# The experts' down product as plain fp32 matmuls, with small blocks in two row groups and three accumulators

### Which function is being tuned?

```python
B, D, F, E, TOP_K = 8, 256, 176, 32, 6      # 8 x 128 tokens
xe = scatter(x2d, expert, position)         # (E, 384, 256)
g = jnp.einsum('ecd,edf->ecf', xe, w_gate)  # w_gate, w_up: (E, 256, 176)
u = jnp.einsum('ecd,edf->ecf', xe, w_up)
ye = jnp.einsum('ecf,efd->ecd', jax.nn.silu(g) * u, w_down)   # w_down: (E, 176, 256)
y = sum over a token's 6 experts of weight * ye
out = x + tanh(g_ffn) * (y + shared_expert(x2d))
```

### Which lines change?

The down product takes its operands as plain fp32, with no high and low parts. The 176 hidden rows are cut into 128 and 48 (`FB`). The block of 48 rows of tile 0 lies in partitions 0 to 47 and that of tile 1 in partitions 64 to 111, and their products are placed in two row groups of the array; the host stores the 48 weight rows twice, zeros between. The hidden tile is 256 wide with zeros behind column 176, and tile 1's second turn starts at column 64, which puts its block at partition 64. VectorE alone copies the turned hidden tile. Both tiles' downs follow the gate/up product of tile 1 and signal together. The host packs gate and up weights into one array, so that an expert's weights are two transfers and not three. There are three accumulators; the last adds go to accumulators 2, 0, 1, and they are loaded in that order.

```diff
-FH = F // 2
+FB = F - P
-ACCS = 2
+ACCS = 3
+SUMMED = [e % ACCS for e in range(E - ACCS, E)]
...
         def load_weights(eng, e, r, done):
-            eng.dma_start(wgu[:, r, :, 0:F], of_expert(w_gate, ...)).then_inc(done, 16)
-            eng.dma_start(wgu[:, r, :, F:2 * F], of_expert(w_up, ...)).then_inc(done, 16)
-            eng.dma_start(wd[:, r, :, :], of_expert(w_down, e, "e (c p) n -> e p c n", p=FH)).then_inc(done, 16)
+            eng.dma_start(wgu[:, r, :, :], of_expert(w_gate_up, e, "e p c f -> e p c f")).then_inc(done, 16)
+            eng.dma_start(wd[:, r, :, :], of_expert(w_down, e, "e p c n -> e p c n")).then_inc(done, 16)
...
TensorE, turn_hidden:
                 for c in range(2):
-                    last = pe.transpose(bank[4 + t][0:FH, c * P:(c + 1) * P], h[:, t, c * FH:(c + 1) * FH], ident)
+                    f0 = c * (P - 64 * t)
+                    last = pe.transpose(bank[4 + t][:, c * P:(c + 1) * P], h[:, t, f0:f0 + P], ident)
...
-            def down(lap, r, t):
-                (waits for the split weights and the split hidden tile)
-                for c in range(2):
-                    last = three_passes(bank[6 + t][:, 0:T],
-                                        (hT_r[:, t, 0, c * P:(c + 1) * P], wd_r[:, r % 2, 0, c, :],
-                                         hT_r[:, t, 1, c * P:(c + 1) * P], wd_r[:, r % 2, 1, c, :]), c == 0, c == 1)
-                last.then_inc(s_y[t], 1)
+            def down(lap, r):
+                e = number(lap, r)
+                pe.wait_ge(s_w_in[r], lap * 32 + 32)
+                for t in range(TILES):
+                    pe.wait_ge(s_hT[t], e + 1)
+                    if static(lap, r) != 0:
+                        pe.wait_ge(s_ys[t], e)
+                    pe.matmul(bank[6 + t][:, 0:T], hT[:, t, 0, :], wd[:, r, 0, :], start=True, stop=False)
+                for t in range(TILES):
+                    rows = slice(64 * t, 64 * t + FB)
+                    last = pe.matmul(bank[6 + t][:, 0:T], hT[rows, t, 1, :], wd[rows, r, 1, :],
+                                     start=False, stop=True, tile_position=(64 * t, 0))
+                last.then_inc(s_y, 1)
...
TensorE, one expert:
                 gate_up(lap, r, 0)
                 if not first:
                     turn_hidden(*prior(lap, r), 1)
-                    down(*prior(lap, r), 0)
                 gate_up(lap, r, 1)
+                if not first:
+                    down(*prior(lap, r))
                 turn_hidden(lap, r, 0)
-                if not first:
-                    down(*prior(lap, r), 1)
...
ScalarE, one expert (hidden_high and down_high are gone):
                 silu(lap, r, 0)
-                if not first:
-                    hidden_high(*prior(lap, r), 1)
                 if not final:
                     gate_up_high(*after(lap, r))
+                silu(lap, r, 1)
                 if not first:
                     scale_y(*prior(lap, r), 0)
-                silu(lap, r, 1)
-                down_high(lap, r)
-                hidden_high(lap, r, 0)
-                if not first:
                     scale_y(*prior(lap, r), 1)
...
VectorE, one expert (down_low and hidden_low are gone):
+            def copy_hidden(lap, r, t):
+                e = number(lap, r)
+                dve.wait_ge(s_hps[t], e + 1)
+                if static(lap, r) != 0:
+                    dve.wait_ge(s_y, e)
+                dve.tensor_copy(hT[:, t, :, :], bank[4 + t][:, 0:2 * P].rearrange("p (c n) -> p c n", c=2)).then_inc(s_hT[t], 1)
...
                 if not final:
                     slots_low(*after(lap, r))
+                if not first:
+                    copy_hidden(*prior(lap, r), 1)
                 hidden(lap, r, 0)
-                if not first:
-                    hidden_low(*prior(lap, r), 1)
                 if not final:
                     gate_up_low(*after(lap, r))
                 hidden(lap, r, 1)
-                down_low(lap, r)
-                hidden_low(lap, r, 0)
                 tokens(lap, r)
+                copy_hidden(lap, r, 0)
...
GpSimd, add_rows:
-                    if static(lap, r) not in (0, 1):
+                    if static(lap, r) not in range(ACCS):
                         pool.wait_ge(s_acc[a], added * 16)
```

More of the change, by code:

```diff
@@ L35 @@
 RING = 6
-ACCS = 2
+ACCS = 3
 FIN_CHUNKS = 4
+SUMMED = [e % ACCS for e in range(E - ACCS, E)]
+ADDED = [len(range(a, E, ACCS)) for a in range(ACCS)]
 GROUPS = [(0, 1), (1, 2), (2, 5), (5, 8)]
@@ L47, with flamingo_block_kernel @@
 VRING = 4
+PARTS = (2 * TILES * KC * P + 2 * KC * 2 * F) + 2 * 2 * 3 * 2 * P + 2 * 2 * KC * 2 * P
 C_IDENT, C_BLOCK, C_TRI, C_IOTA, C_ONES_E, C_ONES_O, C_FLOOR, C_TOKEN, C_CAP, C_EPS, C_END = (
     0, 128, 256, 384, 416, 448, 480, 481, 489, 491, 492)
-def flamingo_block_kernel(nc, x, ctx_kv, ctx_v, g_xattn, g_ffn, wg_router, w_gate, w_up, w_down,
+def flamingo_block_kernel(nc, x, ctx_kv, ctx_v, g_xattn, g_ffn, wg_router, w_gate_up, w_down,
                           ws_gate, ws_up, ws_down, consts, out):
@@ L126, in flamingo_block_kernel @@
         den, att = sb("den", [P, 2, T]), sb("att", [P, 2, T])
-        parts = sb("parts", [P, 31 * T], F32R)
+        h = sb("h", [P, TILES, 2 * P])
+        parts = sb("parts", [P, PARTS], F32R)
         wgu_flat = wgu[:, :, :, :].rearrange("p r c f -> p (r c f)")
@@ L134, in flamingo_block_kernel @@
         wsd, at = carve(wgu_flat, at, 3, T)
-        slot, at = carve(front, 0, RING, TILES, ROW)
+        slot, slots_end = carve(front, 0, RING, TILES, ROW)
         wd, _ = carve(norms, 0, RING, 2, T)
-        wd = wd[0:FH]
         probs_flat = probs[:, :, :, :, :, :].rearrange("p a b c d e -> p (a b c d e)")
@@ L142, in flamingo_block_kernel @@
         sg, at = carve(probs_flat, at, TILES, F)
-        h, at = carve(probs_flat, at, TILES, F)
         ysc, at = carve(probs_flat, at, RING, TILES, T)
-        slotT, hT = sgs[:, 0:T], hs[0:FH, 0:2 * P]
+        hT, at = carve(probs_flat, at, TILES, 2, P)
+        slotT = sgs[:, 0:T]
         per = B // FIN_CHUNKS
-        fin, _ = carve(back, B * T, FIN_CHUNKS, ACCS, per * T)
+        fin = [None] * ACCS
+        fin[SUMMED[1]], at = carve(back, B * T, FIN_CHUNKS, per * T)
+        fin[SUMMED[2]], _ = carve(back, at, FIN_CHUNKS, per * T)
+        fin[SUMMED[0]], _ = carve(front, slots_end, FIN_CHUNKS, per * T)
         slotT_hi, slotT_lo, wgu_r, at = [None] * 2, [None] * 2, [None] * 2, 0
@@ L156, in flamingo_block_kernel @@
             wgu_r[par], at = carve(parts[:, :], at, 2, KC, 2 * F)
[L157 to L160, removed]
         hsT_r, at = carve(parts[:, :], shared_at, 2, 2, 3 * 2 * P)
@@ L203, in flamingo_block_kernel @@
         s_xps, s_xh, s_xl = sem("slots_turned"), sem("slots_high"), sem("slots_low")
-        s_gh, s_gl, s_dh, s_dl = sem("gate_up_w_high"), sem("gate_up_w_low"), sem("down_w_high"), sem("down_w_low")
+        s_gh, s_gl, s_pad = sem("gate_up_w_high"), sem("gate_up_w_low"), sem("hidden_pads")
         s_gu = [sem(f"gate_up{t}") for t in range(TILES)]
@@ L208, in flamingo_block_kernel @@
         s_hps = [sem(f"hidden_turned{t}") for t in range(TILES)]
-        s_hTh = [sem(f"hidden_T_high{t}") for t in range(TILES)]
-        s_hTl = [sem(f"hidden_T_low{t}") for t in range(TILES)]
-        s_y = [sem(f"down{t}") for t in range(TILES)]
+        s_hT = [sem(f"hidden_T{t}") for t in range(TILES)]
+        s_y = sem("down")
         s_ys = [sem(f"y_scaled{t}") for t in range(TILES)]
@@ L219, in flamingo_block_kernel @@
         s_fin = [[sem(f"acc{a}_loaded{c}") for c in range(FIN_CHUNKS)] for a in range(ACCS)]
-        s_part, s_done, s_out = sem("acc0_added"), sem("out_ready"), sem("out_stored")
+        s_part, s_done, s_out = sem("accs_added"), sem("out_ready"), sem("out_stored")
         QK = 3
@@ L261, in load_weights @@
         def load_weights(eng, e, r, done):
-            eng.dma_start(wgu[:, r, :, 0:F], of_expert(w_gate, e, "e (c p) f -> e p c f", p=P)).then_inc(done, 16)
-            eng.dma_start(wgu[:, r, :, F:2 * F], of_expert(w_up, e, "e (c p) f -> e p c f", p=P)).then_inc(done, 16)
-            eng.dma_start(wd[:, r, :, :], of_expert(w_down, e, "e (c p) n -> e p c n", p=FH)).then_inc(done, 16)
+            eng.dma_start(wgu[:, r, :, :], of_expert(w_gate_up, e, "e p c f -> e p c f")).then_inc(done, 16)
+            eng.dma_start(wd[:, r, :, :], of_expert(w_down, e, "e p c n -> e p c n")).then_inc(done, 16)
         def load_slots(eng, e, r, done):
@@ L325, in refill @@
                 e, old = number(lap, r), number(lap - 1, r)
-                sp.wait_ge(s_dh, old + 1)
-                sp.wait_ge(s_dl, old + 1)
+                sp.wait_ge(s_gl, old + 1)
+                sp.wait_ge(s_y, old + 1)
                 load_weights(sp, e, r, s_w_in[r])
@@ L351, in _ @@
             sp.wait_ge(s_y_s, B // 2)
-            for a in range(ACCS):
-                sp.wait_ge(s_acc[a], 16 * TILES * E // ACCS)
+            for a in SUMMED:
```

(83 more changed lines are left out.)

### Where does the old version spend its time?

How to read it: one execution, slowest core, us unless ns; L and a number is a source line. 1 busy time by engine, 2 the same in 40 slices (tenths; PEclk the granted TensorE clock), 3 DMA queues, 4 the chain that set the end, 5 groups by cost and what they waited for, 6 DMA issues and landing times.

```text
span 282.7 us, 7025 instructions
## 1 busy us (share of the span) xinstructions
PE 234.4 (83%) x2090; PEld 196.7 (70%) x2090; DVE 192.9 (68%) x502; ACT 188.1 (67%) x418; POOL 170.9 (60%) x144
## 2 busy tenths in 40 slices
PE   0659988898979389969999999999999999999200
PEld 0134444444548289968999999999999999998200
DVE  3695565736553744367888888888888888886033
ACT  1485766877752563328888888888888888887100
POOL 1355314765777777000866777777778888888800
PEclk9997999999999869999999999999999999999655
DMA  4999999997379833632899999999999999855678
GB/s 156 370 406 422 419 421 420 417 390 263 141 194 343 298 116 141 192 109 55 196 275 251 275 271 276 257 279 267 263 261 274 261 278 276 154 61 70 76 195 270
DMA packets 57204, 71.11 MB, mean 251 GB/s; under 512 B 4736, under 2 KB 51552, under 8 KB 57184
## 3 DMA queue, kind: packets, MB, share of 16 engines
q1 hardware_dynamic: 43712, 52.49, 54.9%
q0 software_dynamic: 11520, 16.26, 29.1%
q10 hardware_dynamic: 1952, 2.10, 2.1%
HBM read 35.45 MB, written 35.39 MB: 251 GB/s over the span
## 4 chain that ended last, share of the span: by engine, by line
PE 75%; DVE 7%; DMA 6%; ACT 5%; issue 3%; POOLq 1%; ACTq 0%; SPq 0%; POOL 0%; DVEq 0%
PE score_ps L444 28%; PE bank L444 19%; PE bank L403 9%; PE score_ps L521 5%; PE bank L554 5%; PE score_ps L383 4%; PE bank L372 3%; DMA acc<-probs,tok_a 2%; DMA front<-in_ctx_dram 2%; ACT probs L641 2%; DVE norms L844 1%; DMA back<-acc 1%; PE bank L424 1%; DVE att L852 1%; ACT den L652 1%
## 5 line engine op out<-in xcount | busy, mean ns | idle before, releaser
L1215 POOL DMA_INDIRECT acc<-probs,tok_a x64 | 105.9, 1654 | 49.5 <-ACT probs L774 27.4
L444 PE MATMUL score_ps<-parts 128*128 128x352 f32 x384 | 74.1, 329 | 0.3 <-issue 0.3
L444 PE MATMUL bank<-parts 88*128 88x256 f32 x384 | 61.1, 295 | 1.0 <-DVE parts L1097 1.0
L444 PEld LDWEIGHTS score_ps<-parts 128*128 128x128 f32 x384 | 60.6, 189 | 0.5 <-issue 0.5
L1184 POOL DMA_INDIRECT slot_rows<-back,dest x48 | 47.9, 999 | 20.8 <-issue 20.8
L444 PEld LDWEIGHTS bank<-parts 88*128 88x128 f32 x384 | 49.5, 190 | 1.6 <-issue 1.5
L641 ACT ACTIVATE probs<-score_ps 128x1024 f32<-128x1024 f32 x32 | 31.0, 1022 | 6.9 <-PE score_ps L383 6.9
L1072 DVE TENSOR_TENSOR parts<-wgu,parts 128x704 fp32r<-128x704 f32 x32 | 28.6, 893 | 7.2 <-ACT parts L736 6.7
L746 ACT ACTIVATE probs<-score_ps 128x176 f32<-128x176 f32 x64 | 20.3, 317 | 18.8 <-PE score_ps L444 18.8
L774 ACT ACTIVATE probs<-bank,front 128x256 f32<-128x256 f32 x64 | 30.2, 472 | 2.3 <-PE bank L444 2.3
L1097 DVE TENSOR_TENSOR parts<-bank,parts 88x256 fp32r<-88x256 f32 x64 | 26.6, 416 | 0.0
(11 more groups left out here) (96 smaller groups left out, 325.6 us busy)
## 6 DMA issues: line engine op xcount, KB each, us to landing
slot_rows<-wgu SPq DMA_DIRECT2D x3, 5120.0 KB, 33.4
front<-slot_rows SPq DMA_DIRECT2D x32, 320.0 KB, 4.1
wgu<-in_L_ffn_w_gate_dram SPq DMA_DIRECT2D x32, 176.0 KB
wgu<-in_L_ffn_w_up_dram SPq DMA_DIRECT2D x32, 176.0 KB
norms<-in_L_ffn_w_down_dram SPq DMA_DIRECT2D x32, 176.0 KB
acc<-wgu SPq DMA_DIRECT2D x2, 1152.0 KB, 39.0
back<-acc SPq DMA_DIRECT2D x8, 256.0 KB, 4.1
vm<-in_ctx_v_dram SPq DMA_DIRECT2D x4, 256.0 KB, 8.9
```

The lines of the kernel that those rows point to most:

```text
L444: mm = pe.matmul(ps, x_part, w_part, start=first and i == 0, stop=last and i == 2)
L1215: pool.indirect_dma_start(out=acc_dram[a][:, :], out_offset=bass.IndirectOffsetOnAxis(ap=tok_a[:, r, t:t + 1], axis=0), in_=ysc[:, r, t, : ...
```

### What were the times without the change?

| | before |
|---|---|
| time, median of 3 | 286.24 us |
| the profiled execution's own time | 284.95 us |
| its span in the trace | 282.7 us |
| TensorE matmul busy | 234.4 us (83%) |
| VectorE busy | 192.9 us (68%) |
| ScalarE busy | 188.1 us (67%) |
| GpSimd busy | 170.9 us (60%) |
| down product, matmuls (384) | 61.1 us |
| gate/up product, matmuls (384) | 74.1 us |
| indirect adds into the accumulators (64) | 105.9 us |

### What happened to the run time?

Change in run time: +2.1%.

The changed kernel took 291.50 us (median of four runs, 290.65 to 292.25), against 286.66 us for the kernel before (four runs, 284.11 to 288.95). The ratio is 1.0213, with a 95% interval of 1.0163 to 1.0262. The kernel is slower, clear of the noise; on which side of 2% it lies stays open. The median is just outside the forecast range of 279 to 291 us.

What follows compares the result with a forecast made beforehand. TensorE was taken to bound the expert loop; a down of 1.35 to 1.55 us against 1.42, with freed gaps, gave -5 to +3 us over 32 experts. Forecast 284.5 us, with 279 to 291 holding it 8 times in 10.

Steps and rivals of the forecast that it cites:

- What bounds the loop: Expert loop: TensorE bounds it, busy 118.65 of 120 us; taking work from ScalarE and VectorE alone frees little.
- freed gaps: Expert loop: small TensorE gaps hidden in the 0.27 us hidden turns, freed at best by some 0.1 us an expert.
- A whole fp32 product: Down product: one whole-array fp32 product of 256 columns takes 0.43 to 0.53 us, an estimate from earlier fp32 records.
- The pair: Down product: the two 48-row blocks in two row groups take about 0.5 us if their halves overlap like the scores.
- The sum: Down product: 1.35 to 1.55 us against 1.42; with freed gaps -0.15 to +0.1 an expert, -5 to +3 over 32.
- The forecast's own way to a slower kernel: Down product: row groups run serially or each fp32 product carries a switch; about 1.75 us, near 296 us in all.
- The accumulators and packed weights: Transfers: the third accumulator's 1 MB clearing and loading fall beside others; packed weights mean fewer packets, and TensorE did not wait for weights.

### Why was the prediction wrong?

The main cause: the pair of 48-row blocks, placed in two row groups between whole-array work, costs 0.78 us an expert where its columns need 0.43. With these blocks left out an expert fell from 4.43 to 3.65 us; with the pair cut into two visits of half the columns it rose to 4.80 us and the kernel to 304.5 us; and with the same blocks as whole-array products, which stream 0.43 us more, it rose by only 0.10, to 4.53 us (295.2 us). That fixed price, 0.35 us, is more than the 0.21 us by which an expert got longer than in the kernel before.

**What bounds the loop: right.** The forecast said that TensorE sets the pace and that relief of VectorE and ScalarE would bring little. From 125 to 245 us they lost 25 and 32 us of busy time, and TensorE kept its 118.7 of 120 us at a granted clock of 1.00. The small gain that was allowed for freed gaps, 0.1 us an expert, did not come from them: gate/up products (0.91 us) and slot turns (0.43) cost what they had cost.

**A whole fp32 product: right, at the low end.** The forecast said 0.43 to 0.53 us for 256 columns. In the kernel with whole-array blocks only, four of them in a row took 1.73 us, 0.43 each, while the three fp32r passes that one replaces took about 0.36 (six in 0.71 us). The Trainium skill, "FP8 and Floating Point Precision", section "TensorE Precision Notes", says that true fp32 makes four passes through the array. The traces come near that: 0.43 us is about 3.6 times the 0.118 us of one fp32r pass of the same width. Two whole products in place of twelve passes gain 0.56 us, but the two 48-row blocks are still to be done, and the gain hangs on their price.

**The pair: the term that failed.** The forecast took about 0.5 us for the pair and nothing for its edges, as half of the 1.00 us in which sixteen fp32 records of small blocks ran in the attention, four blocks at a time. Those sixteen are two sets in one visit (a stretch in which the array works in small blocks). They make four rounds, a round being the blocks that run side by side, and four rounds stream only 4 x 0.215 = 0.86 us. The other 0.14 us is paid once a visit, and halving the 1.00 spread it over two sets; the pair makes a visit of its own. They are also column groups (128 rows by 32 columns of the array). The scores, whose four row groups the forecast named as the model for the overlap, took 1.08 us for the same four rounds, from 62.26 to 63.34 us. And the lone product of 512 columns took 1.06 us, of which 0.86 stream. It stands between two such visits, so the kernel before already showed 0.14 to 0.22 us at the edges of each stretch. Weight loads of the kernel before (L372 is that lone product on the whole array, L403 the column groups, L383 the scores in row groups, L433 whole-array work again):

```profile
60.20 0.30 PEld L372 LDWEIGHTS bank<-norms,cst 128*128 128x128 f32 x2 [0.41 <-issue]
61.26 0.59 PEld L403 LDWEIGHTS bank<-probs,cst 128*32 128x32 f32 x16 [0.76 <-issue]
62.26 0.74 PEld L383 LDWEIGHTS score_ps<-norms 32*128 32x128 f32 x16 [0.41 <-issue]
63.33 0.10 PEld L433 LDWEIGHTS bank<-chosen,tri 128*128 128x128 bf16 x1 [0.33 <-issue]
```

The forecast put this price into the upper bound of the whole products, where none of it fell, and left it out at the pair. In the expert loop the halves of the pair do overlap: 0.63 us from its first record to the next group's, where its four records one after another would need 0.86. But its two rounds take 0.32 and 0.31 us instead of 0.215 each, the last record of the whole products ahead of it 0.10 us more than its like, and the first turn record behind it 0.05 us more, together 0.35 us. The load unit idles 0.33 us ahead of the pair's weights and again ahead of the next turn's, and nowhere else in the expert. The Trainium skill, "TensorEngine Tiling (Array Packing)", section "Key Properties", says that a change of tiling mode drains TensorE. The trace agrees: at the changes read here, in the expert loop and in the attention, the next group's weights go in late and the last records of the group before take about 0.1 us longer, and with the row groups gone from the expert neither is seen.

**The sum.** With 0.43 for each whole product and 0.78 for the pair with its edges, down costs 1.64 us against 1.42, which is +0.22 an expert. The forecast had 1.35 to 1.55 and so -0.07 to +0.13 before the freed gaps. Measured from slot turn to slot turn it is +0.21, and over the 28 steady experts 6.0 us. The last slot turn came 5.7 us later, the last add 6.7 and the end of the span 5.7; the medians differ by 4.8 us, and by 6.4 against the thirteen runs of the kernel before that were made with the experiments (285.1 us). The stretch behind the last add was 14.5 us instead of 15.5. That 1.0 us was not explained; it did not come from the third accumulator, with which, and with the packed weights, the stretch was 15.8 us.

**The forecast's own way to a slower kernel: near in number, not in mechanism.** It named two mechanisms, row groups running one after the other or a switch at each fp32 product, with 1.75 us for the down and 296 us in all. Neither is quite what happened. The row groups overlap and whole fp32 products in a row carry no switch; the switch belongs to entering and leaving the row groups, once an expert. From load to load the down takes 1.11 + 0.63 = 1.74 us, but about 0.1 us of it only moved there from the turn behind, whose weights no longer go in ahead of time. That this is close to 1.75 is luck.

**The accumulators and packed weights: right.** With these two parts alone, and the old down product, the kernel took 284.7 us against 285.1 (ratio 1.0005, 0.9970 to 1.0040).

### What carries over to other kernels?

Small blocks in row groups pay when many stand in a row: the scores' sixteen records took 1.08 us, where one after another at 0.215 they would need 3.4 (an estimate). A lone pair between whole-array products pays its entry and exit, here 0.35 us, and that ate most of the 0.43 us that overlapping saved. Count visits, not blocks: take a visit's time from start to start, subtract what its columns stream, and charge the rest once for each visit. Two rows of the kernel before were enough to see that there is such a rest. Plain fp32 instead of three fp32r passes frees the engines that split the operands, but cost TensorE 0.43 us against 0.36 for 256 columns here, so it is for stages that TensorE does not bound.

### What was not expected of the hardware?

- A visit to the row groups has about 0.20 us inside it that does not depend on columns: 0.63 us with two rounds of 256 columns, 0.42 us with two of 128. It sits in the first and in the last round. With two rounds they took 0.32 and 0.31 us; the scores' four rounds in the kernel before started at 62.26, 62.58, 62.79 and 63.01 us and the next work at 63.34, thus 0.32, 0.21, 0.22 and 0.33. Weights that come late in the middle of a visit are not the reason: the second round's load begins 0.10 us after the first round's product.
- The price of a visit repeated closely: 0.35 us by leaving the pair out, 0.36 us by adding a second visit.
- Once TensorE needed only 3.65 us an expert, it began to wait now and then for slot tiles (up to 0.6 us at a time; 3.79 us an expert on average), with the DMA engines' share at 1.00. A share of 0.99 in the kernel before had cost TensorE next to nothing at 4.22 us an expert.
